# A macaron layer in split fp16: six jobs instead of four by Strassen's method, with the down product 8 chunks behind and the mixing one job sooner

### What does this kernel compute?

```python
def ffn(input):                                  # 256 -> 1024 -> 256
    x = fwht(input.reshape(-1, 256) * SU_ug) / SCALE
    x_up = x @ W_up.T * (Wscale_ug[:INTER] * SCALE)
    x_gate = x @ W_gate.T * (Wscale_ug[INTER:] * SCALE)
    x = fwht(silu(x_gate) * x_up * SU_dp) / SCALE
    return (x @ W_down.T * (Wscale_dp * SCALE)).reshape(input.shape)

def attn(x):                                     # Wr, Wc: upper triangular decay matrices
    return einsum('bes,st->bet', x, Wr + Wc) + bias

x = x + 0.5 * ffn(layernorm(x))
x = x + attn(layernorm(x))
x = x + 0.5 * ffn(layernorm(x))
```

### What does the change do?

Ten jobs are direct and six by Strassen's method. The down product first catches up, two chunks at a time, and then runs 8 chunks behind; `evict_down` moves from chunk 3 to chunk 0. Mixing takes jobs 2 to 9 instead of 3 to 10. The bias is added to x in place, after the first weighting. The second group of the first pair is normalised one job earlier into a buffer of its own. At the start, the scaling of w_down goes from VectorE to ScalarE, `m2d` is made ahead of the eviction of chunk 5, and the last part of wdn is made with each quarter.

```diff
-    MIX_JOB = [3, 4, 5, 6, 7, 8, 9, 10]
+    MIX_JOB = [2, 3, 4, 5, 6, 7, 8, 9]
-    NJC = 12
+    NJC = 10
-    NP = 8
+    NP = 12
+    def downs_at(K):
+        if K < LAG:
+            return []
+        return [2 * (K - LAG), 2 * (K - LAG) + 1] if K < LAG + 3 else [K - LAG + 3]
+    DOWN_NEXT = KC - LAG + 3
...
             def mix_bias(g):
                 pool.wait_ge(x_ffn, g * TT + TT)
-                pool.wait_ge(x_mix, g)
-                pool.tensor_tensor(mixx, xs[:, g, :, :],
+                pool.wait_ge(xn_ready[MIX], g * TT + TT)
+                pool.tensor_tensor(xs[:, g, :, :], xs[:, g, :, :],
                                    bias[:, :].unsqueeze(1).to_broadcast([P, TT, D]), ALU.add).then_inc(bias_added, 1)
...
                 if g is not None:
                     ln_scalars(MIX, g)
+                    if j == NJC - 2:
+                        ln_scalars(XTRA, 0)
+                    mix_weight(g, 0, xn[:, MIX], mixp, (xn_ready[MIX], g * TT + TT), mixp_ready)
                     mix_bias(g)
-                    mix_weight(g, 0, xn[:, MIX], mixp, (xn_ready[MIX], g * TT + TT), mixp_ready)
                     mix_weight(g, 1, mixv, mixv, (mixv_ready, 2 * g + 2), mixv_weighted)
...
-                if K >= LAG:
-                    down(K - LAG)
+                for K_down in downs_at(K):
+                    down(K_down)
...
             def wd_lo(r):
...
+                dve.tensor_scalar(wdn[:, r:NC:4, HI_DN, :], wdn[:, r:NC:4, HI, :], 1.0 / LO_UP, None, ALU.mult)\
+                   .then_inc(wdlo_ready, 1)
...
-                if K == 10:
-                    dve.wait_ge(wdhi_ready, NC)
-                    dve.tensor_scalar(wdn[:, :, HI_DN, :], wdn[:, :, HI, :], 1.0 / LO_UP, None, ALU.mult)\
-                       .then_inc(wdlo_ready, 1)
...
             for K in range(KC):
                 j, c = divmod(K, NC)
                 g = MIX_OF.get(j)
+                if c == 0 and j >= 2:
+                    evict_down(j - 2)
+                if j == NJC - 1:
+                    for u in {2: (A22, S1), 3: (A11, A12), 4: (S3, S2, S4)}.get(c, ()):
                         x_unit_lo(dve, u)
...
+                if j == NJC - 2 and c == 3:
+                    dve.wait_ge(x_mix, GROUPS[0][1] + 1)
+                    layer_stats(XTRA, GROUPS[0][1])
+                    mean_var(XTRA, 0)
...
-                if c == 3 and j >= 2:
-                    evict_down(j - 2)
+                if K == 5:
+                    dve.wait_ge(mx_T, 1)
+                    chained(dve.tensor_reduce(m2[:, :], T[0][0:2, 0:P], AX_X, ALU.max))
+                    dve.tensor_scalar(m2d[:, :], ident[0:2, 0:2], m2[:, 0:1], None, ALU.mult).then_inc(m2d_ready, 1)
...
-                    dve.tensor_tensor(xs[:, g, :, :], mixx, mixu, ALU.add).then_inc(x_mix, 1)
+                    dve.tensor_tensor(xs[:, g, :, :], xs[:, g, :, :], mixu, ALU.add).then_inc(x_mix, 1)
             act_lo(KC - 1, KC - 1)
             for v in range(NP):
-                if v == 6:
-                    evict_down(NJ - 4)
+                if v == 0:
+                    evict_down(NJC - 2)
```

More of the change, by code:

```diff
@@ L62, in macaron_kernel @@
     HT = TT // 2
-    PREP, MIX = 0, 1
-    MIX_JOB = [3, 4, 5, 6, 7, 8, 9, 10]
+    PREP, MIX, XTRA = 0, 1, 2
+    MIX_JOB = [2, 3, 4, 5, 6, 7, 8, 9]
     MIX_OF = {j: g for g, j in enumerate(MIX_JOB)}
@@ L74, in bank_before @@
         return max((k for k in range(K) if bank_of(k) == bank_of(K)), default=None)
-    NJC = 12
+    NJC = 10
     KC = NJC * NC
-    NP = 8
+    NP = 12
+    NS = NP // 4
+    def downs_at(K):
[3 more added lines that the diff above has]
+    DOWN_NEXT = KC - LAG + 3
+    D_SLOTS = [(0, 1, 1, 1), (1, 1, 0, 1), (1, 0, 1, 1), (1, 1, 1, 1), (1, 1, 1, 1), (1, 1, 1, 1), (1, 1, 1, 1),
+               (1, 1, 1, 1), (1, 1, 1, 1), (1, 1, 0, 1), (0, 1, 0, 1), (0, 1, 0, 1)]
+    EVICT_IN = {2: NJC - 1, 4: NJC, 6: NJC + 1, 8: NJC + 2}
     NSTEP = 6
     C11, C12, C22, C21 = range(4)
-    A11, A12, A22, S1, S3, S2, S4 = range(7)
+    A22, S1, A11, A12, S3, S2, S4 = range(7)
+    S_MADE = {S1: 1, S3: 2, S2: 3, S4: 4}
     T1, T2, T3, T4 = range(4)
@@ L132, in macaron_kernel @@
         wn = sb("wn", [P, 2, NC, D])
-        mixp, mixu, mixv, mixx = (wn[:, a, TT * b:TT * b + TT, :] for a in range(2) for b in range(2))
+        mixp, mixu, mixv, xn_x = (wn[:, a, TT * b:TT * b + TT, :] for a in range(2) for b in range(2))
         bias = sb("bias", [P, D])
[L135 to L140, removed]
+        stats = sb("stats", [P, 3, TT, 6])
+        mv = sb("mv", [P, 3, TT, 2])
+        ve = sb("ve", [P, 3, TT])
+        nmean = sb("nmean", [P, 3, TT])
+        rstd = sb("rstd", [P, 3, TT])
+        nmr = sb("nmr", [P, 3, TT])
         mhalf = sb("mhalf", [P, TT])
@@ L155, in macaron_kernel @@
         coli = sb("coli", [P, P], I32)
-        par = sb("par", [P, P], I32)
-        part = sb("part", [P, P], I32)
+        par = xs0[:, 0, 0, 0:2 * P].bitcast(I32)
+        part = xs0[:, 0, 1, 0:2 * P].bitcast(I32)
         had = sb("had", [P, P])
@@ L197, in macaron_kernel @@
         Tf = wn8[:, 4:8].rearrange("p t (q f) -> p t q f", q=4)
-        S_OF = {S1: wn8[:, 0], S2: wn8[:, 1], S3: wn8[:, 2], S4: wn8[:, 3]}
+        wb6 = wb[:, :, :, :, :].rearrange("p a b c d -> p (a b c d)").rearrange("p (u s) -> p u s", u=6)
+        S_OF = [{S1: a[:, 0], S2: a[:, 1], S3: a[:, 2], S4: a[:, 3]} for a in (wb6, wn8, wn8)]
+        xn_of = [xn[:, PREP], xn[:, MIX], xn_x]
         p5c = {GATE: wn8[:, 4], UP: wn8[:, 5]}
@@ L218, in macaron_kernel, with x_source @@
         sils = [sil[:, i] for i in range(NB)] + [silx[:, :]]
[L220 to L224, removed]
+        XS_OF.append(XS_OF[0])
+        GROUPS = [(2 + 2 * i, 3 + 2 * i) for i in range(NS)]
+        B_KIND = [XTRA] + [MIX] * (NS - 1)
+        B_LN = [0] + [NGRP + i for i in range(NS - 1)]
+        def x_source(i, u):
+            if u in S_OF[i]:
+                return S_OF[i][u].rearrange("p (t k) -> p t k", t=TT)
+            k, half_d = {A11: (PREP, 0), A12: (PREP, 1), A22: (B_KIND[i], 1)}[u]
+            return xn_of[k][:, :, P * half_d:P * half_d + P]
         def w_block(kind, v, name, h):
@@ L276, in macaron_kernel @@
         wlo_ready = sem("wlo_ready")
+        sug_ready = sem("sug_ready")
         mx_ready = sem("mx_ready")
@@ L307, in macaron_kernel @@
         ahi_ready = sem("ahi_ready")
-        xn_ready = [sem("xn_ready_prep"), sem("xn_ready_mix")]
+        xn_ready = [sem("xn_ready_prep"), sem("xn_ready_mix"), sem("xn_ready_xtra")]
         a32_ready = sem("a32_ready")
@@ L312, in macaron_kernel @@
         x_mix = sem("x_mix")
-        stats_ready = [sem("stats_ready_prep"), sem("stats_ready_mix")]
-        mv_ready = [sem("mv_ready_prep"), sem("mv_ready_mix")]
+        stats_ready = [sem("stats_ready_prep"), sem("stats_ready_mix"), sem("stats_ready_xtra")]
+        mv_ready = [sem("mv_ready_prep"), sem("mv_ready_mix"), sem("mv_ready_xtra")]
         xhl_ready = sem("xhl_ready")
-        ln_small = [sem("ln_small_prep"), sem("ln_small_mix")]
+        ln_small = [sem("ln_small_prep"), sem("ln_small_mix"), sem("ln_small_xtra")]
         bias_added = sem("bias_added")
@@ L352, in x_unit_lo @@
             eng.wait_ge(xh_ready, n + 1)
-            eng.tensor_tensor(st[:, LO].rearrange("p (t k) -> p t k", t=TT), x_source(n % XU),
+            eng.tensor_tensor(st[:, LO].rearrange("p (t k) -> p t k", t=TT), x_source(n // XU, n % XU),
                               st[:, HI].rearrange("p (t k) -> p t k", t=TT), ALU.subtract).then_inc(xl_ready, 1)
@@ L418, in _ @@
                 transpose_unit(XU + u)
-            for j in range(NJC - 1, NJ - 1):
+            store(NJC - 1)
+            store(NJC)
+            sp.wait_ge(step4_done[GATE], 4)
+            sp.wait_ge(step4_done[UP], 4)
+            for u in range(XU):
+                transpose_unit(2 * XU + u)
+            for j in range(NJC + 1, NJ - 1):
                 store(j)
@@ L456, in _ @@
                     w_butterfly(pool, q, kind)
+            pool.wait_ge(mx_ready, 1)
             for b in range(2):
@@ L517, in w_combos, with w_combos_lo @@
                 pool.tensor_tensor(Tf[:, T4], even[1], Tf[:, T2], ALU.subtract).then_inc(tf_ready, 1)
+            def w_combos_lo(i, kind):
                 for n, t in enumerate((T1, T3, T2, T4)):
@@ L521, in w_combos, with half_rows, x_first_sum, x_other_sums @@
                         .then_inc(wT_lo, 1)
-            def x_combos(i):
-                pool.wait_ge(x_mix, NGRP)
-                pool.wait_ge(xl_ready, XU * i)
-                pool.wait_ge(xn_ready[PREP], (NJC + i + 1) * TT)
[L528 to L534, removed]
+            def half_rows(k, h):
+                return xn_of[k][:, :, P * h:P * h + P]
+            def x_first_sum(i):
+                if i:
+                    pool.wait_ge(x_mix, NGRP)
+                if i == 2:
+                    pool.wait_ge(xl_ready, XU * i)
+                b = B_KIND[i]
```

(153 more changed lines are left out.)

12 lines of the change are left out of this document (removed).

### What did one profiled run look like?

The page is one execution under the profiler, slowest core; times in us unless marked ns, Lnnn a source line. Parts: engine busy times, 40 slices in busy tenths (PEclk is TensorE's granted clock), DMA queues, the critical chain, the costliest instruction groups (busy, mean ns, idle before and its releaser), DMA issues.

```text
span 534.5 us, 8319 instructions
## 1 busy us (share of the span) xinstructions
PE 518.7 (97%) x3150; PEld 312.8 (59%) x3150; DVE 393.1 (74%) x700; ACT 259.6 (49%) x455; POOL 184.6 (35%) x193
## 2 busy tenths in 40 slices
PE   7898999999999999999999999999999899999997
PEld 6443456556565655656565565656555455666586
DVE  8966675737887969888796988879664667565552
ACT  3784653455345363534536343453643976445510
POOL 1895763734324151432415143242501451000000
PEclk9998999999999999999999999999999999999999
DMA  7802030110202011020201102030170044001012
GB/s 262 329 1 40 1 40 0 21 22 1 40 0 40 2 20 21 2 39 2 40 0 21 21 0 42 0 80 1 48 130 29 13 80 98 1 2 40 1 40 80
DMA packets 45041, 22.06 MB, mean 41 GB/s; under 512 B 38828, under 2 KB 41672, under 8 KB 45000
## 3 DMA queue, kind: packets, MB, share of 16 engines
q1 hardware_dynamic: 45000, 21.52, 16.3%
HBM read 7.88 MB, written 4.19 MB: 23 GB/s over the span
## 4 chain that ended last, share of the span: by engine, by line
PE 82%; DVE 9%; ACT 5%; issue 2%; DMA 1%; POOL 1%; SPq 0%; DVEq 0%; ACTq 0%; POOLq 0%
PE Dn L689 25%; PE U L672 13%; PE G L672 13%; PE T L672 12%; PE U L713 5%; PE G L713 5%; PE T L713 4%; DVE a L1211 2%; ACT xn L814 2%; PE U L602 1%; PE Dn L706 1%; PE G L689 1%; PE T L689 1%; DVE act L1216 1%; DVE wn L1269 1%
## 5 line engine op out<-in xcount | busy, mean ns | idle before, releaser
L689 PE MATMUL Dn<-wdn,act 128*128 128x256 f16 x1272 | 156.2, 273 | 1.8 <-DVE wdn L1204 1.3
L933 ACT ACTIVATE act<-a 128x512 f16<-128x512 f32 x116 | 73.3, 632 | 167.0 <-DVE a L1211 156.0
L689 PEld LDWEIGHTS Dn<-wdn,act 128*128 128x128 f16 x1272 | 124.2, 98 | 39.3 <-DVE wdn L1204 1.8
L672 PE MATMUL G<-xT,wug 128*128 128x512 f16 x402 | 98.6, 381 | 1.4 <-ACT wug L850 0.7
L672 PE MATMUL U<-xT,wug 128*128 128x512 f16 x402 | 98.9, 382 | 0.0
L1216 DVE SCALAR_TENSOR_TENSOR act<-act,a 128x512 f16<-128x512 f16 x116 | 96.1, 829 | 0.1
L1211 DVE SCALAR_TENSOR_TENSOR a<-U,beta,sil 128x512 f32<-128x512 f32 x67 | 49.8, 743 | 54.6 <-PE U L672 27.7
L672 PE MATMUL T<-xT,wug 128*128 128x512 f16 x348 | 79.8, 379 | 0.0
L672 PEld LDWEIGHTS U<-xT,wug 128*128 128x128 f16 x402 | 39.7, 99 | 48.2 <-issue 1.6
L672 PEld LDWEIGHTS G<-xT,wug 128*128 128x128 f16 x402 | 39.0, 98 | 38.5 <-issue 3.3
L985 ACT ACTIVATE sil<-G,sug 128x512 f32<-128x512 f32 x67 | 45.6, 680 | 25.5 <-PE G L672 24.2
(11 more groups left out here) (206 smaller groups left out, 627.1 us busy)
## 6 DMA issues: line engine op xcount, KB each, us to landing
xs<-in_L_attn_x_dram SPq DMA_DIRECT2D x7, 512.0 KB, 11.5
out_dram<-xs SPq DMA_DIRECT2D x14, 256.0 KB, 2.2
wn<-in_L_ffn_W_up_dram SPq DMA_DIRECT2D x4, 256.0 KB, 5.4
wn<-in_L_ffn_W_gate_dram SPq DMA_DIRECT2D x4, 256.0 KB, 5.6
wds<-in_L_ffn_W_down_dram SPq DMA_DIRECT2D x2, 512.0 KB, 6.9
xs<-in_L_attn_x_dram SPq DMA_DIRECT2D x2, 256.0 KB, 2.9
out_dram<-xs SPq DMA_DIRECT2D x4, 128.0 KB, 1.9
xT<-xhl SPq DMA_TRANSPOSE x23, 3.0
```

The source lines that it names most:

```text
L672: mm = pe.matmul(banks[bank_of(K)][:, :], wug[:, kind, w, kb, c * P:(c + 1) * P], xT[:, fs, h, :, kb, :], start=(n == 0), stop=(n == 5))
L689: mm = pe.matmul(into[t // 2][:, (t % 2) * D:(t % 2 + 1) * D], acts[SLOT_OF[K]][:, a, t * P:(t + 1) * P], wdn[:, c, w, :], start=(c == 0 a ...
L933: sc.activation(acts[SLOT_OF[K]][:, HI], a32[:, N % NB, :], ACT.Copy, scale=1.0 / LO_UP)\
```

### How long did it take before?

| | |
|---|---|
| time, median of 3 runs | 536.36 us (536.34 to 537.74) |
| the profiled execution, its time and its span | 536.32 us, 534.5 us |
| TensorE (PE) busy | 518.7 us, 97% of the span |
| VectorE (DVE) busy | 393.1 us, 74% |
| ScalarE (ACT) busy | 259.6 us, 49% |
| GpSimd (POOL) busy | 184.6 us, 35% |
| PE idle from 0 to 80 us | 9.3 us |
| PE idle from 80 to 367 us | 0.1 us |
| PE idle from 367 to 455 us | 3.6 us |
| PE waits for DVE wdn L1204 | 1.3 us, once |
| PE waits in the Strassen stage | 1.3 us for the DMA of wdT, 1.4 us for ACT U L941 |
| mean granted clock of PE | 0.997; 0.94 from 40 to 50 us, 0.89 from 50 to 60 us |

### What was predicted before the run?

It took TensorE, busy for 97% of the span, to bound the kernel. About 526 us without new waits, plus 17.6 us of eviction stalls and 5.6 us for the bias addition, gave 549 us, between 537 and 560 us.

### Faster or slower?

Run time went up by 7.9%.

The changed kernel takes 578.57 us (578.09 to 579.52, 4 runs), the kernel before 536.84 us in the runs beside it: a ratio of 1.079, with a 95% interval of 1.078 to 1.081. It is 42 us slower. The forecast was slower too, but 549 us with 560 us as its upper end.

A forecast was written before the change was run, and what follows sets the result against it.

The forecast's parts named there:

- TensorE bounds the kernel, and 24 matmuls fewer are worth 5.2 us: Over the whole span TensorE is busy 97%; a Strassen pair has 168 matmuls against 192 in a direct pair, saving 5.2 us.
- The start gives back some 2.5 us: In the first 80 us, TensorE's waits for m2d (2.4 us) and wdn (1.3 us) shrink, perhaps 2.5 us back.
- The entry to the Strassen stage gives back 2.5 us: Where the Strassen stage begins, some 2.5 us of waits may go too.
- its eighth stall: The last of eight 2.2 us stalls, one after each of the eight mixing jobs, 17.6 us together.
- The evictions behind chunk 7's mixing stall TensorE for 2.2 us at each mixing job: At a job's first down product, evictions end near 278.05, TensorE arrives at 275.86: 2.2 us, eight times, 17.6 us.
- The bias pass adds 0.7 us per mixing job: GpSimd's bias addition, moved into chunks 4 and 5, stretches VectorE's act operation: 0.7 us per mixing job, 5.6 us in all.
- The forecast's own row: In the old trace, a GpSimd pass of 2.35 us stretches a VectorE act operation from 0.68 to 2.41 us.
- VectorE catches up by chunk 4, so the stalls repeat: VectorE is caught up by chunk 4 of every job, so the stalls repeat in each mixing job rather than fade.

### Why the forecast had the direction and not the size

The main cause of the 42 us is that VectorE's evictions (its four additions of the finished job's down product to x) come too late for the first down product of every job, so that TensorE waits, and that each of these stalls is followed by slow matmuls. The evictions are late for two reasons: they stand at chunk 0, behind the mixing of chunk 7, and GpSimd's bias pass stretches a VectorE operation in chunk 4. With the bias pass put back into a buffer of its own ahead of the first weighting, and with the down product 9 chunks behind and the evictions at chunk 1, the kernel takes 535.2 us instead of 578.6 us; with either edit alone it takes 554.6 or 554.8 us. The spans of the two profiled executions, with neither edit and with both, differ by 44.3 us. Of these, 28.2 us are waits that have gone (31.4 to 6.0 us for the evictions, 4.0 to 1.2 us at the entry to the Strassen stage), and 16.3 us are TensorE's busy time (529.4 to 513.1 us) with the same 3126 instructions; the two make 44.5 us.

Step by step, as the forecast had it:

- TensorE bounds the kernel, and 24 matmuls fewer are worth 5.2 us. The 24 are gone from the count (3150 to 3126). What they are worth could only be seen once the stalls had been taken away: with both edits TensorE is busy for 513.1 us, 5.6 us less than before the change. As much is lost again to the stalls that are left (6.0 us of waits for the evictions against 0.4 us before). The kernel with both edits takes 535.2 us against 536.3 us, a difference that is not clear of noise (interval of the ratio 0.9971 to 1.0005).
- The start gives back some 2.5 us. In the profiled execution it gave back 1.0 us: by chunk 12 TensorE stands 0.3 us later than before, but has one down product (1.31 us) more behind it. The wait for m2d (2.4 us) and the slow matmuls behind it are gone. Against that, a wait for the scaled rows of the last quarter of w grew from 0.3 to 1.7 us, and the wait for wdn, the fp16 parts of w_down, grew from 1.3 to 2.6 us: its last part was ready 1.0 us sooner (67.9 instead of 68.9 us), but TensorE stood there 2.4 us sooner. And four matmuls at 12.2 us ran at a lower clock (3.6 us instead of 1.95 us). This last loss belongs to the execution and not to the kernel: in the profiled executions with either edit alone, whose start is the same, these four took 1.96 us and TensorE reached chunk 12 at 69.2 instead of 70.5 us, so that the start gave back 2.4 us there. The size of this step was right but for that.
- The entry to the Strassen stage gives back 2.5 us. It did not: what was a DMA wait of 1.3 us and a copy wait of 1.4 us became a wait of 4.0 us for ScalarE's copies, which stand behind the last mixing. Slow matmuls behind it cost 2.5 us more. This step was wrong in sign, since the lateness that was forecast for every job reaches the entry too; the forecast had counted that lateness, as its eighth stall, and still taken 2.5 us off for the entry.
- The evictions behind chunk 7's mixing stall TensorE for 2.2 us at each mixing job. This is right for the lateness of the evictions alone: with only the bias pass put back, six stalls are 2.16 or 2.17 us.
- The bias pass adds 0.7 us per mixing job. **This term failed in size.** It added 2.15 us: VectorE's act operation of chunk 4, which makes the low half of the activation, took 2.83 us instead of 0.68 us, and nothing later in the job took it up, so the stall became 4.33 us. The forecast's own row, an act operation that grew from 0.68 to 2.41 us under a GpSimd pass, was the better estimate (1.7 us). The bias pass began while VectorE was still making the low half of x, took 3.33 instead of 2.36 us, and the act operation ended 0.54 us after it (188.56 against 188.02 us): of its own 0.68 us nearly all was still to do when the pass ended. The Trainium skill, page "GPSIMD Engine Reference", section "1. Specifications", says that GpSimd's SBUF interfaces are shared with VectorE and contend with its instructions that have two SBUF inputs; the trace agrees, with 2.83 us for this operation on two SBUF inputs, while the up eviction with a PSUM input kept its 0.72 us beside a GpSimd pass.
- VectorE catches up by chunk 4, so the stalls repeat. This is right: it waits 2.1 us there in seven of the eight mixing jobs and 1.9 us in the last, and six stalls are 4.32 or 4.33 us.
- **What the sum left out is the clock.** The granted clock, 0.997 in the mean before, is 0.962 after, with matmuls at the 1.2 GHz level instead of 2.4 GHz (granted clock 0.50, for instance from 204 to 206 us) after each of these stalls. That is 1.7 to 2.3 us per place and 13.2 us in all seven, to which the forecast gave nothing. The profile before already had such a place: behind the 2.4 us wait for m2d the next 12 matmuls took 2.02 and 2.62 us instead of 1.46 and 1.46 us, 1.7 us more. Eight stalls at that price would have added 14 us to the sum. The Trainium skill, page "TensorE: Matmul & The Clock Gate", section "HAM oscillation — how this bites in real kernels", tells of a kernel whose recurring waits leave every tile to start at the lower clock, so that the transition is paid each time; the trace agrees, in seven places out of seven, while with the bias pass put back alone, at stalls of 2.17 us, it was so in two places of six.

With what was measured the sum closes. From 536.4 us: 5.2 us less for the matmuls and 1.0 us less at the start, 31.0 us more for the seven stalls (31.4 us against 0.4 us), 13.2 us for the slow matmuls behind them, and at the entry 2.0 us more of waits (5.1 us against 3.1 us) and 2.5 us of slow matmuls: 578.9 us, against 578.6 us in the median and 579.5 us in the profiled execution. In the same terms the forecast had 20.7 us of new waits (eight stalls of 2.9 us, less the 2.5 us at the entry) where 33.0 us came, no slow matmuls where 15.7 us came, and 2.5 us back at the start where 1.0 us came.

### What carries over to other kernels?

An engine that is busy for 74% of the span can still be the one that is late, if its heavy work lies in one stretch of the period: before moving a step with a consumer on the bounding engine, find in the timeline how late the engine is at that very chunk, and add what a moved GpSimd pass will do to VectorE operations on two SBUF inputs there (here nearly the length of the pass, not a third of it). Price a stall of the bounding TensorE with the slow matmuls that may follow it, from any stall that the old trace already has, and let the range reach from none of them to all. Two causes that feed one wait are only told apart by undoing each alone and then both, as either edit alone won back just over half.

### What did the runs show of the hardware?

- A stall of TensorE can cost more than its length, and does not always. In the changed kernel the clock was down after all six stalls of 4.3 us, after the one of 5.4 us and after the wait of 4.0 us. After 2.16 or 2.17 us (the bias pass put back alone) it was down in two places of six, with matmuls of the same shapes around them. With the evictions one chunk later alone it was down after 2.00 us in two of two, after 1.67 or 1.68 us in none of three, and after 3.39 us; after 3.29 us (both edits) it was not. Stalls of one length thus differ by 1.7 us in what they cost.
- Nor is it the same from execution to execution: behind the wait of 1.49 us at 12.2 us, which all five kernels have, four matmuls took 3.6 us in two of the five profiled executions and 1.95 or 1.96 us in three.
- A VectorE operation on two SBUF inputs and a GpSimd pass did not share here, they took turns for whole instructions: 0.68 us became 2.42 and 2.83 us, ending 0.54 us after the pass both times, the pass took 3.33 instead of 2.36 us when it began under a VectorE operation, and a pair of scans took 3.40 instead of 2.33 us beside a pass of 1.72 us.
